# Tokens of a chunk in another order, and a second fold of the outputs' terms on GpSimd

### Which function is being tuned?

```python
q, k, v = (silu(short_conv(x @ W.T, conv)) for each of q, k, v)
beta = sigmoid(x @ Wb.T)
q, k = l2norm(q), l2norm(k)               # per head; q is then scaled by dk ** -0.5

def step(S, inp):                         # one token; S is 8 x 8 for each sequence and head
    q_t, k_t, v_t, b_t = inp
    v_new = (v_t - einsum('bhd,bhdm->bhm', k_t, S)) * b_t[..., None]
    S = S + einsum('bhd,bhm->bhdm', k_t, v_new)
    o_t = einsum('bhd,bhdm->bhm', q_t, S)
    return S, o_t
S, o = scan(step, S0, (q, k, v, beta))    # over the 512 tokens
out = (o * rsqrt(mean(o * o) + eps) * o_norm_w) @ Wo.T
```

### What does the change do?

Within a chunk the 64 tokens lie in another order in the buffers of q, k, v, beta and what comes from them: before by block and step (n, j), after by pair of steps, block, and step in the pair (a, n, j). One step of all blocks is then every second element of 32 instead of every fourth of 64. An operation over several steps that cross the border of the pairs becomes two. ScalarE puts the tokens in this order as it writes silu and the first exponential of beta, one instruction for each pair of steps, and its copies of `delta_stage` are split the same way. In `delta_outputs` GpSimd folds the terms a second time, so that VectorE's sum reads two terms and the extra one. The order of the outputs is as before.

```diff
+        LATER = [[(a, max(i + 1, 2 * a)) for a in range(BS // 2) if 2 * a + 1 > i] for i in range(BS - 1)]
-        GROUP_OPS = BS + 4
+        GROUP_OPS = BS + 5
...
-            by_step = wv[:].rearrange("p f (n j) -> p f j n", j=BS)
-            k_step = pin[:, 0].rearrange("p d (n j) -> p d j n", j=BS)
+            by_step = wv[:].rearrange("p f (a n j) -> p f a j n", a=BS // 2, j=2)
+            k_step = pin[:, 0].rearrange("p d (a n j) -> p d a j n", a=BS // 2, j=2)
...
                 for i in range(BS - 1):
-                    last = tt(kk[:, :, FIRST[i]:FIRST[i + 1]], by_step[:, 0:HD, i + 1:], bc(k_step[:, :, i], 2, BS - 1 - i),
-                              ALU.mult)
+                    for a, j in LATER[i]:
+                        to = FIRST[i] + j - i - 1
+                        last = tt(kk[:, :, to:to + 2 * a + 2 - j], by_step[:, 0:HD, a, j - 2 * a:],
+                                  bc(k_step[:, :, i // 2, i % 2], 2, 2 * a + 2 - j), ALU.mult)
                     last.then_inc(pre, 1)
...
-                    tt(by_step[:, :, i + 1:], by_step[:, :, i + 1:], part, ALU.subtract).then_inc(pre, 1)
+                    for a, j in LATER[i]:
+                        steps = by_step[:, :, a, j - 2 * a:]
+                        last = tt(steps, steps, wv_part[:, :, j - i - 1:2 * a + 1 - i], ALU.subtract)
+                    last.then_inc(pre, 1)
...
-                tt(qk[:, :, 0:2], q_step[:, :, 0:2], k_step[:, :, 0::2], ALU.mult).then_inc(qk_products, 1)
-                tt(qk[:, :, 2:4], q_step[:, :, 1:3], bc(k_step[:, :, 3], 2, 2), ALU.mult).then_inc(qk_products, 1)
+                tt(qk[:, :, 0], q_step[:, :, 0, 0], k_step[:, :, 0, 0], ALU.mult)
+                tt(qk[:, :, 1:3], bc(q_step[:, :, 0, 1], 2, 2), k_step[:, :, 1], ALU.mult).then_inc(qk_products, 1)
+                tt(qk[:, :, 3], q_step[:, :, 1, 0], k_step[:, :, 1, 1], ALU.mult).then_inc(qk_products, 1)
...
                 tt(rows[:, :, HD // 2:HD], rows[:, :, 0:HD // 2], rows[:, :, HD // 2:HD], ALU.add).then_inc(o_part, 1)
+                pool.wait_ge(o_part, at + GROUP_OPS - 1)
+                tt(rows[:, :, 3 * HD // 4:HD], rows[:, :, HD // 2:3 * HD // 4], rows[:, :, 3 * HD // 4:HD], ALU.add).then_inc(o_part, 1)
...
-                nc.scalar.activation(nw[late].rearrange("p n a d j -> p (n a) d j"),
-                                     wv[:, 0:HD, t].rearrange("p d (x j) -> p x d j", j=2), ACT.Copy, scale=-1.0).then_inc(staged, 1)
+                steps = wv[:].rearrange("p f (a n j) -> p a n f j", a=BS // 2, j=2)
+                for a in range(BS // 2):
+                    last = nc.scalar.activation(nw[late][:, :, a], steps[:, a, n, 0:HD], ACT.Copy, scale=-1.0)
+                last.then_inc(staged, 1)
...
+            def timed(x, a):
+                return x.rearrange("p (b n a j) -> p a (b n) j", b=B, a=BS // 2, j=2)[:, a].rearrange("p (b n) j -> p b n j", b=B)
+            def paired(x, a):
+                return x.rearrange("p (b a n j) -> p a b n j", b=B, a=BS // 2, j=2)[:, a]
...
-                nc.scalar.activation(qkv[:, z], bank[:, (QB, KB, QB)[z], :], ACT.Silu).then_inc(silu_ready, 1)
+                for a in range(BS // 2):
+                    last = nc.scalar.activation(paired(qkv[:, z], a), timed(bank[:, (QB, KB, QB)[z], :], a), ACT.Silu)
+                last.then_inc(silu_ready, 1)
...
-                nc.scalar.activation(beta_T[:], bank[0:H, KB, :], ACT.Exp, scale=-1.0).then_inc(beta_exp, 1)
+                for a in range(BS // 2):
+                    last = nc.scalar.activation(paired(beta_T[:], a), timed(bank[0:H, KB, :], a), ACT.Exp, scale=-1.0)
+                last.then_inc(beta_exp, 1)
...
-                        "p (t m d) -> p t m d", m=HD, d=HD + 1)[:, :, :, HD // 2:], AX_X, ALU.add).then_inc(o_summed, 1)
+                        "p (t m d) -> p t m d", m=HD, d=HD + 1)[:, :, :, 3 * HD // 4:], AX_X, ALU.add).then_inc(o_summed, 1)
```

More of the change, by code:

```diff
@@ L839, in _ @@
             keys, values = wv[:, 0:HD], wv[:, HD:2 * HD]
-            by_step = wv[:].rearrange("p f (n j) -> p f j n", j=BS)
-            k_step = pin[:, 0].rearrange("p d (n j) -> p d j n", j=BS)
-            q_step = q_p[:].rearrange("p d (n j) -> p d j n", j=BS)
-            turned = q_t[:].rearrange("p (n j) d -> p n j d", j=BS)
+            by_step = wv[:].rearrange("p f (a n j) -> p f a j n", a=BS // 2, j=2)
+            k_step = pin[:, 0].rearrange("p d (a n j) -> p d a j n", a=BS // 2, j=2)
+            q_step = q_p[:].rearrange("p d (a n j) -> p d a j n", a=BS // 2, j=2)
+            turned = q_t[:].rearrange("p (a n j) d -> p n a j d", a=BS // 2, j=2)
             def delta_keys(c):
@@ L870, in delta_solve @@
                     pool.wait_ge(pre, base + 2 * i)
-                    tt(part, bc(by_step[:, :, i], 2, BS - 1 - i), bc(kdot[:, FIRST[i]:FIRST[i + 1]], 1, 2 * HD), ALU.mult
+                    tt(part, bc(by_step[:, :, i // 2, i % 2], 2, BS - 1 - i), bc(kdot[:, FIRST[i]:FIRST[i + 1]], 1, 2 * HD), ALU.mult
                        ).then_inc(pre, 1)
                     pool.wait_ge(pre, base + 2 * i + 1)
-                    tt(by_step[:, :, i + 1:], by_step[:, :, i + 1:], part, ALU.subtract).then_inc(pre, 1)
+                    for a, j in LATER[i]:
+                        steps = by_step[:, :, a, j - 2 * a:]
+                        last = tt(steps, steps, wv_part[:, :, j - i - 1:2 * a + 1 - i], ALU.subtract)
+                    last.then_inc(pre, 1)
             def delta_queries(c):
@@ L903, in delta_outputs @@
                     s_at = hist[:, first + (j > 0):end + (j > 0), :, :, BS]
-                    tt(oq[:, :, j, :, 0:HD], s_at, bc(turned[:, n, j], 2, HD), ALU.mult
+                    tt(oq[:, :, j, :, 0:HD], s_at, bc(turned[:, n, j // 2, j % 2], 2, HD), ALU.mult
                        ).then_inc(o_part, 1)
@@ L1108, in delta_stage @@
                         act.wait_ge(step, 4 * (NB * c - NB // 2) - 1)
-                t = slice(HALF * late, HALF * late + HALF)
                 n = slice(NB // 2 * late, NB // 2 * late + NB // 2)
-                nc.scalar.activation(nw[late].rearrange("p n a d j -> p (n a) d j"),
-                                     wv[:, 0:HD, t].rearrange("p d (x j) -> p x d j", j=2), ACT.Copy, scale=-1.0).then_inc(staged, 1)
-                nc.scalar.copy(k_now[late], pin[:, 0, :, t]).then_inc(staged, 1)
-                nc.scalar.copy(prod[:, n, :, :, HD].rearrange("p n a m j -> p (n a) m j"),
-                               wv[:, HD:2 * HD, t].rearrange("p m (x j) -> p x m j", j=2)).then_inc(staged, 1)
+                steps = wv[:].rearrange("p f (a n j) -> p a n f j", a=BS // 2, j=2)
[3 more added lines that the diff above has]
+                for a in range(BS // 2):
+                    last = nc.scalar.copy(k_now[late].rearrange("p d (n a j) -> p a d n j", a=BS // 2, j=2)[:, a],
+                                          pin[:, 0].rearrange("p d (a n j) -> p a d n j", a=BS // 2, j=2)[:, a, :, n])
+                last.then_inc(staged, 1)
+                for a in range(BS // 2):
+                    last = nc.scalar.copy(prod[:, n, a, :, HD], steps[:, a, n, HD:2 * HD])
+                last.then_inc(staged, 1)
             def prep_xnT(c, first=False, tb=KB):
@@ L1411, in first_silu @@
                     act.wait_ge((k_stored, v_stored, q_stored)[r], 16)
-                nc.scalar.activation(qkv[:, z], bank[:, FIRST_BANKS[c][name], :], ACT.Silu).then_inc(silu_ready, 1)
+                for a in range(BS // 2):
+                    last = nc.scalar.activation(paired(qkv[:, z], a), timed(bank[:, FIRST_BANKS[c][name], :], a), ACT.Silu)
+                last.then_inc(silu_ready, 1)
             def first_beta(c):
@@ L1417, in first_beta @@
                     act.wait_ge(beta_stored, 16)
-                nc.scalar.activation(beta_T[:], bank[0:H, FIRST_BANKS[c]["beta"], :], ACT.Exp, scale=-1.0
-                                     ).then_inc(beta_exp, 1)
+                for a in range(BS // 2):
+                    last = nc.scalar.activation(paired(beta_T[:], a), timed(bank[0:H, FIRST_BANKS[c]["beta"], :], a), ACT.Exp,
+                                                scale=-1.0)
+                last.then_inc(beta_exp, 1)
                 act.wait_ge(beta_exp, c + 1)
@@ L2848, in first_keys @@
                 for i in range(BS - 1):
-                    tt(kk[:, :, FIRST[i]:FIRST[i + 1]], by_step[:, 0:HD, i + 1:], bc(k_step[:, :, i], 2, BS - 1 - i),
-                       ALU.mult).then_inc(pre, 1)
+                    for a, j in LATER[i]:
+                        to = FIRST[i] + j - i - 1
+                        last = tt(kk[:, :, to:to + 2 * a + 2 - j], by_step[:, 0:HD, a, j - 2 * a:],
+                                  bc(k_step[:, :, i // 2, i % 2], 2, 2 * a + 2 - j), ALU.mult)
+                    last.then_inc(pre, 1)
             def first_values():
```

### Where does the old version spend its time?

One profiled execution on the slowest core, in us unless ns is written; L12 is line 12 of the kernel. 1 busy time (PEld: TensorE's weight loads), 2 busy tenths in 40 slices (PEclk: granted clock), 3 DMA queues, 4 the chain that ended last, 5 costly groups with the idle time before them and its releaser, 6 DMA issues.

```text
span 739.5 us, 17438 instructions
## 1 busy us (share of the span) xinstructions
PE 606.8 (82%) x5467; PEld 488.8 (66%) x5467; DVE 581.1 (79%) x1668; ACT 470.3 (64%) x1240; POOL 476.4 (64%) x500
## 2 busy tenths in 40 slices
PE   5826273997988979968687989999989999969797
PEld 5514151785876858757576668769878888857776
DVE  4478999898989989899897959879888797554435
ACT  3985558598897986956375748547565655453442
POOL 2019999899999999999838505435437604754334
PEclk9967577999999999999999999999999999999999
DMA  6341221313214122130010443356456545655622
GB/s 233 75 116 30 67 65 33 101 29 92 57 33 113 28 65 66 32 100 16 27 46 0 130 111 113 105 155 170 130 155 173 166 130 150 179 157 153 192 62 76
DMA packets 104688, 72.70 MB, mean 98 GB/s; under 512 B 44833, under 2 KB 92577, under 8 KB 104353
## 3 DMA queue, kind: packets, MB, share of 16 engines
q1 hardware_dynamic: 100000, 62.27, 29.7%
q0 software_dynamic: 4608, 9.45, 4.7%
HBM read 44.48 MB, written 27.20 MB: 97 GB/s over the span
## 4 chain that ended last, share of the span: by engine, by line
PE 28%; ACT 6%; DVE 5%; SPq 4%; issue 4%; DMA 3%; POOL 1%; ACTq 0%; DVEq 0%; POOLq 0%
PE bank L2184 5%; PE bank L2165 4%; PE bank L2088 4%; PE bank L2057 3%; PE bank L2212 2%; PE bank L1910 2%; PE bank L2155 1%; ACT prod_mem L1342 1%; PE bank L1882 1%; ACT wv L1384 1%; PE bank L2094 1%; DMA hid<-in_w 1%; SPq L646 1%; ACT hid L1207 1%; SPq L643 1%
## 5 line engine op out<-in xcount | busy, mean ns | idle before, releaser
L1882 PE MATMUL bank<-w,hid 128*128 128x128 f32 x768 | 98.4, 283 | 14.4 <-DVE x L2769 5.3
L1882 PEld LDWEIGHTS bank<-w,hid 128*128 128x128 f32 x768 | 93.7, 197 | 23.1 <-issue 13.1
L904 POOL TENSOR_TENSOR oq_mem<-hist_mem,q_t 128x384 f32<-128x384 f32 (+1 forms) x96 | 101.5, 1090 | 0.0
L1207 ACT ACTIVATE hid<-bank 128x512 f32<-128x512 f32 x112 | 62.1, 599 | 35.7 <-PE bank L1862 26.6
L2184 PE MATMUL bank<-w,wv 128*128 x428 | 61.9, 288 | 11.1 <-ACT wv L1384 10.4
L1860 PE MATMUL bank<-xT_h,w_h 128*128 128x512 f32 x112 | 49.7, 444 | 24.1 <-ACT hid L1207 14.9
L1002 POOL DMA_INDIRECT qkv<-s_ys,back_at x32 | 30.5, 952 | 56.3 <-DMA s_ys<-q_t 41.7
L2184 PEld LDWEIGHTS bank<-w,wv 128*128 128x128 f32 x428 | 53.9, 196 | 18.3 <-issue 18.0
L2637 DVE TENSOR_REDUCE hist_mem<-hist_mem 128x64 f32<-128x320 f32 x128 | 62.2, 486 | 3.4
L2627 DVE TENSOR_REDUCE u<-prod_mem 128x32 f32<-128x288 f32 x128 | 57.7, 451 | 3.5
L2619 DVE TENSOR_TENSOR prod_mem<-hist_mem,bank 128x256 f32<-128x256 f32 x128 | 54.0, 422 | 5.3
(11 more groups left out here) (306 smaller groups left out, 1742.3 us busy)
## 6 DMA issues: line engine op xcount, KB each, us to landing
hid<-in_w SPq DMA_DIRECT2D x72, 128.0 KB
s_qkv<-qkv SPq DMA_DIRECT2D x24, 256.0 KB, 2.6
pin<-s_xs SPq DMA_DIRECT2D x71, 64.0 KB
pin<-s_qkv SPq DMA_DIRECT2D x16, 256.0 KB, 2.8
kk<-in_w SPq DMA_DIRECT2D x30, 128.0 KB
s_ys<-q_p SPq DMA_DIRECT2D x28, 128.0 KB
s_ys<-q_t SPq DMA_DIRECT2D x23, 128.0 KB
s_xs<-zeros SPq DMA_DIRECT2D x40, 64.0 KB
```

The lines of the kernel that those rows point to most:

```text
L904: tt(oq[:, :, j, :, 0:HD], s_at, bc(turned[:, n, j], 2, HD), ALU.mult).then_inc(o_part, 1)
L1207: nc.scalar.activation(hid[:, e % 2, f], bank[:, ZB + f, :], ACT.Relu).then_inc(hid_ready, 1)
L1882: last = nc.tensor.matmul(bank[:, y_bank(e, wide), tokens], hid[:, e % 2, f, tokens], w2[:, e, f], start=(f == 0), stop=(f == FC - 1))
```

### How fast was the old version?

| What | Value |
|---|---|
| Median of 3 runs | 737.87 us (735.15 to 740.31) |
| Profiled execution: its time, its span | 741.49 us, 739.5 us |
| TensorE (PE) busy | 606.8 us, 82% |
| VectorE (DVE) busy | 581.1 us, 79% |
| ScalarE (ACT) busy | 470.3 us, 64% |
| GpSimd (POOL) busy | 476.4 us, 64% |
| Mean granted clock of TensorE | 0.942 |

### What did the forecast say?

Four engines nearly full in the recurrence, none alone setting the end; VectorE waits for ScalarE's norms. ScalarE takes back most of VectorE's gain, the last two chunks gain about 1 us each, start and last fold cost about 1: 735 us, 727 to 746.

### What happened to the run time?

The kernel now needs 1.4% more time.

The changed kernel takes 747.4 us (median of 10 runs, 743.0 to 752.0), the one before 737.3 us (10 runs, 733.2 to 740.3): a ratio of 1.0139, 95% interval 1.0105 to 1.0173. It is slower, and just outside the range that was forecast (727 to 746 us).

The account below looks back on a forecast made before the run.

Parts of the forecast that it names:

- VectorE's sums save 1.0 us a chunk: In the recurrence, VectorE's sums of the outputs read three terms instead of five, saving 1.04 us a chunk.
- GpSimd ends 0.6 us a chunk shorter: In the recurrence, faster steps of two on GpSimd outweigh the second folds and extra instructions by 0.6 us a chunk.
- the case that was assumed: On GpSimd, every second element reads like contiguous ones, saving 1.6 us in the solve and 2.2 us in the products.
- Adding savings and costs of an engine into one sum: For GpSimd a chunk: folds 2.7 us and three more instructions 0.5 us, set against savings of 1.6 and 2.2 us.
- The last two chunks gain about 1 us each: In the recurrence's last two chunks, where ScalarE has no preparation left, VectorE gains about 1 us each.
- ScalarE's splits cost 1.6 us a chunk, half of it in the way: Split silus, beta and copies cost 0.16 us each, 1.6 us a chunk, about half ahead of the norms VectorE awaits.
- The way to slower that was named: Steps of two read as slowly as four; GpSimd grows 3.2 us a chunk, giving 749 us; slower had chance 0.23.

### Why was the prediction wrong?

It forecast 735 us, slightly faster; the kernel took 747.4 us against 737.3. The main cause is the second fold on GpSimd: with that one instruction left out (the outputs then lack two of the terms), and all else of the change in place, the kernel took 735.4 us, about 12 us less, and with the fold and VectorE's shorter sum alone put into the old kernel it took 756.2 us, where the old kernel beside it took 738.7.

- **VectorE's sums save 1.0 us a chunk: right in size, nothing on the path.** They fell from 1138 to 754 and from 814 to 575 ns. In the steady chunks (3 and 4, counted from 0 to 7) it brought nothing: with the short sum, no fold and ScalarE's instructions whole, they took 46.5 us each, as in the old kernel. VectorE had only come earlier to its waits for ScalarE, which grew over four chunks from 4.8 to 6.4 us for the norms and from none to 1.6 us for `xnT_h`, an input of the projections. The prediction did expect the gain to be taken back there, but by ScalarE's splits; it would have been nil without them.
- **GpSimd ends 0.6 us a chunk shorter: the step that failed first.** Folds were put at 2.7 us and took 2.8. The savings were put at 3.8 less 0.5 us for three more instructions, 3.3; they are 2.5: 1.3 in the solve (its six, now seven instructions from 9.3 to 8.0 us), 0.8 in the products of keys (3.5 to 2.7), 0.4 in those of queries (2.3 to 1.9). So by instructions GpSimd works 0.3 us a chunk longer, and a gap of about 0.08 us stands ahead of each fold besides. The solve came near the case that was assumed, steps of two that read like contiguous ones (1865 ns for 768 elements against 1836 in a contiguous fold); the products, strided twice, did not: 256 keys take 854 ns, a contiguous fold of as many 747.
- **Adding savings and costs of an engine into one sum: the step behind most of the loss.** Even the right sum, 0.3 us and three gaps a chunk, comes to some 4 to 5 us over eight chunks, not 10. The sum hid where they stand. Of the 2.5 us saved, 2.1 lie in the products of keys and the solve, early in a chunk, and no wait of VectorE for the solve's end shows in the old kernel's trace: the new order alone gave a ratio of 0.9969 (0.9933 to 1.0006), not told apart from the old kernel. The folds stand directly ahead of the sums for which VectorE stops in program order: ahead of the longest of these stops GpSimd works 28.6 us without a wait, and 25.5 us without the folds. VectorE's waits for the sums went from 3.4 to 12.4 us between 60 and 400 us, and to 2.3 us with the fold left out. GpSimd's wait for VectorE's query sums, which stands between the solve and the folds, grew from 1.0 to 7.2 us between 88 and 345 us, so part of what it saved became idle time. Not all did: the fold with the short sum cost 2.3% in the old order and 1.4% in the new one, so the order took back about 7 us. Moving the query sums forward in four chunks cut VectorE's waits for the folds to 8.3 us, but the time hardly (ratio 1.0106, 1.0041 to 1.0171): how the loss divides between this wait and the work of the folds stays open.
- **The last two chunks gain about 1 us each: wrong in sign.** They became 0.6 and 2.2 us longer. They were taken as VectorE's because ScalarE prepares nothing there; but GpSimd holds it back there. In the old kernel VectorE already waited 1.5 us for GpSimd at the head of the last chunk; now its longest single wait, 4.6 us, stands there, for the fold of the chunk before.
- **ScalarE's splits cost 1.6 us a chunk, half of it in the way: total too large, effect about right.** A split was put at 0.16 us; back to back it costs 0.06 us for a silu (0.60 to 0.66) and 0.09 for a copy (0.95 to 1.23 for three). In chunk 4 ScalarE is busy 39.6 us before and 40.5 after, 0.8 us more, and nearly all of that is in the way, so the 0.8 us came out by two errors that cancel. Chunks 3 and 4 grew from 46.5 to 47.3 and 47.1 us with the splits and no fold, and took 46.5 us with neither. But this is not what made the kernel slower: with the fold in place, making the instructions whole moved the ratio only from 1.0139 to 1.0125. Chunks 3 and 4 then took 46.9 us; 0.2 us of that is VectorE's wait for the fold, and what else keeps them from 46.5 was not traced.
- **The way to slower that was named** had steps of two reading as slowly as steps of four. They do not: an instruction of the solve over 768 elements fell from 2228 to 1865 ns. The end was near that way's 749 us by luck, for another reason. The Trainium skill's page "GPSIMD Engine Reference", section "Performance pitfalls for Q7 kernels", puts the border at steps of 8 bytes and the price above it at half as much again per element. The trace agrees with the border's direction: from 16 to 8 bytes the solve went from 2.65 to 2.19 ns an element ((2228 - 870) / 512 and (1865 - 743) / 512), so the price with one operand strided is 21%; with both strided, in the products of keys, it is 43% (3.79 and 2.64 ns, from 1652 - 683 over 256 and 854 - 516 over 128). For these kinds of instruction the measurement decides.

### What carries over to other kernels?

Work moved to an engine must be priced where it lands: ask what stands behind it in that engine's order and who waits for that, not only what the engine's sum a round comes to. A saving ahead of a wait and a cost behind it need not cancel: here a fold that cost 2.3% alone still cost 1.4% beside savings that by instructions nearly equalled it (2.5 us a chunk against 2.8). Where four engines are equally full, look at the rounds in which the usual bound is absent (the first and the last ones here): the next engine sets their time, and a change that is hidden in the steady rounds shows there.

### What did the hardware show that was not expected?

- VectorE too reads steps of two faster than steps of four: in the first chunk its products of the solve, where one operand is strided, fell from 1071 to 693 ns over 512 elements and from 612 to 424 ns over 256. The one over 768 fell from 2222 to 1082 ns, but not by the steps alone: the subtraction over as many took 1570 ns before, and a product on GpSimd ran beside the 2222 for its first 0.9 us.
- An instruction of ScalarE that is split into two is cheaper than the two durations say, since neighbours overlap: two copies of 128 elements show 284 ns each, yet the pair takes 0.51 us where the whole one takes 0.41.
